# Cross-attention and routed experts: the context loaded turned, keys and values of a quad made in four pieces

## The edit

The context comes from the host as (64, batches, 77), so the features lie on partitions, and a load goes straight into ctxT, which now has two buffers; the transposes, their tile and the copy out of PSUM go. The keys are made in phases 0 and 1 and the values in phases 2 and 3, two batches in each. For the first quad, phase 1 makes all keys and phase 2 all values. The counts on the semaphores double accordingly. In SyncE's list the load of a later context moves behind the key transfers and waits for the values product that last reads its buffer.

```diff
-    KV, DC = ctx_in.shape[1:]
+    DC, _, KV = ctx_in.shape
-        ctx_rows = sb("ctx_rows", [KV, 2, CB, DC + 1])
-        ctxT = sb("ctxT", [DC + 1, CB * KV])
+        ctxT = sb("ctxT", [DC + 1, 2, CB * KV])
...
+        def quad_piece(k, phase):
+            if isinstance(k, int) and k < 0:
+                return (phase == 1, 0, CB, 2) if phase in (1, 2) else None
+            first = phase % 2 * (CB // 2)
+            return phase < 2, first, first + CB // 2, phase % 2 + 1
...
             def load_ctx(c, u):
                 if c >= 2:
-                    sp.wait_ge(ctxT_ps, c - 1)
-                src = ctx_in[c * CB:(c + 1) * CB]
-                sp.dma_start(ctx_rows[:, u, :, 0:DC], src.rearrange("b p d -> p b d")).then_inc(ctx_rows_in[u], 16)
+                    sp.wait_ge(v_ps, 2 * c - 2)
+                sp.dma_start(ctxT[0:DC, u, :], ctx_in[:, c * CB:(c + 1) * CB, :].rearrange("d b k -> d (b k)")
+                             ).then_inc(ctx_in_now[u], 16)
...
             for c in range(QUADS):
                 if c % 2 == 0 and c // 2 + 1 < LOADS:
                     load_x(c // 2 + 1)
+                mask_keys(c, c % 2)
                 if c + 2 < QUADS:
                     load_ctx(c + 2, c % 2)
-                mask_keys(c, c % 2)
                 place_values(c, c % 2)
...
# ScalarE
-                    if phase == 0:
-                        act.wait_ge(ctxT_ps, c + 1)
-                        at(act, v_ps, c)
-                        nc.scalar.activation(ctxT[:, :], misc_ps[0:DC + 1, 0:CB * KV], ACT.Copy).then_inc(ctxT_sb, 1)
-                    if phase == 1:
-                        act.wait_ge(k_ps, c + 1)
-                        at(act, km_in[buf], km_count(buf, pair))
-                        nc.scalar.activation(kst[:, buf, 0, :], misc_ps[:, 0:CB * KV], ACT.Copy).then_inc(kh_done, 1)
+                        if keys:
+                            act.wait_ge(k_ps, 2 * c + pieces)
+                            if j0 == 0:
+                                at(act, km_in[buf], km_count(buf, pair))
+                            nc.scalar.activation(kst[:, buf, 0, now], misc_ps[:, now], ACT.Copy).then_inc(kh_done, new)
...
# VectorE
+                            if keys:
+                                dve.wait_ge(kh_done, 2 * c + pieces)
+                                nc.vector.tensor_tensor(kst[:, buf, 1, now], misc_ps[:, now], kst[:, buf, 0, now].bitcast(F32),
+                                                        ALU.subtract).then_inc(k_done, new)
...
# TensorE
-                    if phase == 0:
-                        pe.wait_ge(ctx_rows_in[buf], pair * 16 + 16)
-                        for j in range(CB):
-                            last = nc.tensor.transpose(misc_ps[0:DC + 1, j * KV:(j + 1) * KV], ctx_rows[:, buf, j, :],
-                                                       ident[0:KV, 0:KV])
-                        last.then_inc(ctxT_ps, 1)
-                    if phase == 1:
-                        if isinstance(k, int) and k < 0:
-                            pe.wait_ge(k_weights_in, 32)
-                        nc.tensor.matmul(misc_ps[:, 0:CB * KV], wk[:, :], ctxT[:, :], start=True, stop=True).then_inc(k_ps, 1)
-                    if phase == 2:
...
+                    if quad_piece(k, phase):
+                        keys, j0, j1, _ = quad_piece(k, phase)
+                        new = 2 if j1 - j0 == CB else 1
+                        now = slice(j0 * KV, j1 * KV)
+                        if keys:
...
+                            nc.tensor.matmul(misc_ps[:, now], wk[:, :], ctxT[:, buf, now],
+                                             start=True, stop=True).then_inc(k_ps, new)
+                        else:
...
+                            for j in range(j0, j1):
+                                last = nc.tensor.matmul(misc_ps[0:KV, j * D:(j + 1) * D], ctxT[:, buf, j * KV:(j + 1) * KV],
+                                                        wv[:, :], start=True, stop=True)
+                            last.then_inc(v_ps, new)
```

More of the change, by code:

```diff
@@ L237, in flamingo @@
         x_in = sem("x_in")
-        ctx_rows_in = [sem(f"ctx_rows_in{u}") for u in range(2)]
+        ctx_in_now = [sem(f"ctx_in_now{u}") for u in range(2)]
         gates_done = sem("gates_done")
@@ L241, in flamingo @@
         bo_scaled = sem("bo_scaled")
-        ctxT_ps = sem("ctxT_ps")
-        ctxT_sb = sem("ctxT_sb")
         k_ps = sem("k_ps")
@@ L441, in mask_keys @@
             def mask_keys(c, u):
-                sp.wait_ge(k_done, c + 1)
+                sp.wait_ge(k_done, 2 * c + 2)
                 if c == 0:
@@ L456, in place_values @@
             def place_values(c, u):
-                sp.wait_ge(v_odd_done, c + 1)
-                sp.wait_ge(v_rows_done, c + 1)
+                sp.wait_ge(v_odd_done, 2 * c + 2)
+                sp.wait_ge(v_rows_done, 2 * c + 2)
                 if c == 0:
@@ L686, in step @@
                     routing_consts(k)
-            pool.wait_ge(k_done, 1)
+            pool.wait_ge(k_done, 2)
             pool.wait_ge(masks_made, 6)
@@ L726, in first_masks @@
             def first_masks():
-                act.wait_ge(k_done, 1)
+                act.wait_ge(k_done, 2)
                 act.wait_ge(masks_made, 6)
@@ L772, in step @@
-                    if phase == 2:
[L773 to L785, removed]
+                    if quad_piece(k, phase):
+                        keys, j0, j1, pieces = quad_piece(k, phase)
+                        new = 2 if j1 - j0 == CB else 1
[6 more added lines that the diff above has]
+                        else:
+                            act.wait_ge(v_ps, 2 * c + pieces)
+                            if isinstance(c, int) and c == 0:
+                                act.wait_ge(masks_made, 9)
+                            if j0 == 0:
+                                at(act, av_done, 8 * c - 8)
+                            rows_ps = misc_ps[0:HI, j0 * D:j1 * D].rearrange("p (a s c) -> p a s c", s=2, c=CT)
+                            nc.scalar.activation(
+                                v_pairs[0:HI, buf, j0:j1, :, 0].rearrange("p b x d c -> p (b x) (d c)"),
+                                rows_ps[:, :, 0], ACT.Copy).then_inc(v_even_done, new)
+                            if j0 == 0:
+                                at(act, v_in[u // CB], (turn + 1) * V_IN)
+                            nc.scalar.activation(
+                                v_rows[0:HI, j0:j1, :, 1].rearrange("p b x c -> p (b x) c"),
+                                rows_ps[:, :, 1], ACT.Copy).then_inc(v_odd_done, new)
@@ L885, in _ @@
         def _(dve):
-            nc.vector.memset(ctx_rows[:, :, :, DC:DC + 1], 1.0).then_inc(masks_made, 1)
+            nc.vector.memset(ctxT[DC:DC + 1, :, :], 1.0).then_inc(masks_made, 1)
             nc.vector.memset(zero_eps[:, 0:1], 0.0).then_inc(masks_made, 1)
@@ L1075, in keys_values @@
                         buf = 1 - u // CB
-                        if phase == 1:
[L1077 to L1085, removed]
+                        if quad_piece(k, phase):
+                            keys, j0, j1, pieces = quad_piece(k, phase)
+                            new = 2 if j1 - j0 == CB else 1
+                            now = slice(j0 * KV, j1 * KV)
+                            if keys:
+                                dve.wait_ge(kh_done, 2 * c + pieces)
+                                nc.vector.tensor_tensor(kst[:, buf, 1, now], misc_ps[:, now], kst[:, buf, 0, now].bitcast(F32),
+                                                        ALU.subtract).then_inc(k_done, new)
+                            else:
+                                dve.wait_ge(v_ps, 2 * c + pieces)
+                                if j0 == 0 and c >= 1:
+                                    dve.wait_ge(v_in[(c - 1) % 2], ((c - 1) // 2 + 1) * V_IN)
+                                nc.vector.tensor_copy(
+                                    v_rows[HI:KV, j0:j1, :, :, :].rearrange("p b x s (c d) -> p (b x s) c d", c=CH),
+                                    misc_ps[HI:KV, j0 * D:j1 * D].rearrange("p (a d c) -> p a c d", d=DK, c=CH)).then_inc(v_rows_done, new)
                 def norms():
@@ L1360, in quad_read @@
                 c, _, phase = quad(k, u, turn)
-                if phase == 0:
[L1362 to L1367, removed]
+                if quad_piece(k, phase):
+                    keys, _, _, pieces = quad_piece(k, phase)
+                    if keys:
+                        pe.wait_ge(k_done, 2 * c + pieces)
+                    else:
+                        pe.wait_ge(v_odd_done, 2 * c + pieces)
+                        pe.wait_ge(v_rows_done, 2 * c + pieces)
             def turn_table(n):
@@ L1452, in step @@
                         quad_read(k - 1, (u - 1) % XB, -1)
-                    if phase == 0:
-                        pe.wait_ge(ctx_rows_in[buf], pair * 16 + 16)
-                        for j in range(CB):
```

(29 more changed lines are left out.)

## What the kernel has to compute

```python
# x: (64, 128, 128)   ctx_512: (64, 77, 64)   all float32; 16 heads of 8; 8 experts, top 2
def xattn(q, kv):                       # q = layernorm(x), kv = ctx_512
    qh = (q @ Wq + bq) -> heads
    kh = (kv @ Wk + bk) -> heads        # Wk: (64, 128)
    vh = (kv @ Wv + bv) -> heads        # Wv: (64, 128)
    attn = softmax(qh @ kh^T / sqrt(8))
    return (attn @ vh) @ Wo + bo
x = x + tanh(g_xattn) * xattn(layernorm(x), ctx_512)
x = x + tanh(g_ffn) * top2_of_8_experts(layernorm(x))     # 128 -> 512 -> 128, gelu
```

## The kernel as it stood

| what | value |
|---|---|
| measured time, median of 3 runs | 676.75 us (675.2 to 676.76) |
| the profiled execution's own time | 675.13 us |
| span of its profile | 673.4 us |
| TensorE (PE) busy | 633.1 us, 94% |
| VectorE (DVE) busy | 502.6 us, 75% |
| ScalarE (ACT) busy | 466.4 us, 69% |
| GpSimd (POOL) busy | 445.4 us, 66% |
| PE's share of the chain that ended last | 81% |

### Its profile

The page is one execution under the profiler, slowest core; times in us unless marked ns, Lnnn a source line. Parts: engine busy times, 40 slices in busy tenths (PEclk is TensorE's granted clock), DMA queues, the critical chain, the costliest instruction groups (busy, mean ns, idle before and its releaser), DMA issues.

```text
span 673.4 us, 20731 instructions
## 1 busy us (share of the span) xinstructions
PE 633.1 (94%) x6078; PEld 550.2 (82%) x6078; DVE 502.6 (75%) x1815; ACT 466.4 (69%) x1206; POOL 445.4 (66%) x572
## 2 busy tenths in 40 slices
PE   4999999999999999999999988999999999999991
PEld 2777877777777777778778768899999999999991
DVE  5567678898887777777888776777766666677886
ACT  3466667777777777777777767766545555578887
POOL 6334444357776777776677777777777777666663
PEclk9999999999999999999999999999999999999996
DMA  5122461172252322322112522345323333366788
GB/s 116 23 55 48 125 175 23 23 186 44 44 111 48 75 46 42 73 47 47 35 36 44 89 61 69 84 108 124 104 80 90 86 90 87 89 182 177 199 240 256
DMA packets 108329, 61.96 MB, mean 92 GB/s; under 512 B 62546, under 2 KB 97748, under 8 KB 108244
## 3 DMA queue, kind: packets, MB, share of 16 engines
q1 hardware_dynamic: 99024, 42.96, 28.8%
q0 software_dynamic: 8768, 17.86, 8.0%
q10 hardware_dynamic: 452, 0.15, 0.1%
HBM read 30.33 MB, written 24.07 MB: 81 GB/s over the span
## 4 chain that ended last, share of the span: by engine, by line
PE 81%; DVE 8%; issue 6%; ACT 3%; DVEq 1%; POOL 0%; ACTq 0%; POOLq 0%
PE pair_ps L1577 16%; PE pair_ps L1424 7%; PE av_ps L1441 7%; PE s_ps L1414 6%; PE s_ps L1391 5%; PE s_ps L1561 4%; PE s_ps L1562 4%; PE s_ps L1563 4%; PE av_ps L1438 4%; PE misc_ps L1506 4%; PE misc_ps L1467 3%; PE pair_ps L1484 3%; PE misc_ps L1508 2%; PE misc_ps L1544 2%; PE pair_ps L1428 2%
## 5 line engine op out<-in xcount | busy, mean ns | idle before, releaser
L703 POOL DMA_INDIRECT expert_out<-late,row_now x142 | 150.8, 1062 | 55.7 <-issue 36.9
L681 POOL DMA_INDIRECT routed<-soon x128 | 129.8, 1014 | 33.5 <-issue 31.7
L857 ACT ACTIVATE late<-s_ps,late 128x256 f32<-128x256 f32 x284 | 111.2, 475 | 58.6 <-PE s_ps L1563 58.4
L1577 PE MATMUL pair_ps<-late 128*128 128x128 f32 x1136 | 138.2, 275 | 0.3 <-ACT late L857 0.3
L1577 PEld LDWEIGHTS pair_ps<-late 128*128 128x128 f32 x1136 | 132.8, 192 | 0.6 <-ACT late L857 0.5
L650 POOL TENSOR_TENSOR rstd<-mean_var,half_power 128x2 f32<-128x2 f32 (+1 forms) x69 | 49.2, 713 | 113.6 <-DVE mean_var L1106 112.4
L962 DVE TENSOR_REDUCE mx<-s_ps 128x8 fp32r<-128x616 f32 x128 | 102.2, 799 | 14.2 <-PE s_ps L1391 12.4
L759 ACT ACTIVATE soon<-pair_ps 128x512 f32<-128x512 f32 x128 | 76.4, 597 | 39.1 <-PE pair_ps L1424 36.9
L1561 PE MATMUL s_ps<-km 128*128 128x256 f32 x284 | 86.7, 305 | 0.0
L1424 PE MATMUL pair_ps<-ident,soon 128*128 128x128 f32 x512 | 81.3, 282 | 0.7 <-ACT soon L759 0.7
L1562 PE MATMUL s_ps<-km 128*128 128x256 f32 x284 | 80.7, 284 | 0.0
(11 more groups left out here) (208 smaller groups left out, 1455.5 us busy)
## 6 DMA issues: line engine op xcount, KB each, us to landing
late<-routed SPq DMA_DIRECT2D x71, 129.0 KB
soon<-expert_out SPq DMA_DIRECT2D x16, 512.0 KB, 4.8
km<-kst SPq DMA_DIRECT2D x248, 19.2 KB
xs<-in_x SPq DMA_DIRECT2D x8, 512.0 KB
arena<-in_L_ffn_W SPq DMA_DIRECT2D x2, 2048.0 KB, 10.1
out_x<-xs SPq DMA_DIRECT2D x16, 256.0 KB, 3.9
expert_out<-late,row_now POOLq DMA_INDIRECT x142
soon<-v_rows SPq DMA_DIRECT2D x128, 3.2 KB
```

The source lines that it names most:

```text
L681: nc.gpsimd.indirect_dma_start(out=routed, out_offset=bass.IndirectOffsetOnAxis(ap=nrow[:, d, c, D + 1:D + 2].bitcast(I32), axis=0), in_=n ...
L703: nc.gpsimd.indirect_dma_start(out=expert_out, out_offset=bass.IndirectOffsetOnAxis(ap=row_now[:, u, s_:s_ + 1], axis=0), in_=yb[:, u, s_, ...
L857: nc.scalar.activation(hT[:, v, c, :], st_ps[:, v, c // 2, (c % 2) * TILE:(c % 2 + 1) * TILE], ACT.Gelu_apprx_tanh, bias=wbuf[:, v, O_B1 + ...
L1577: last = nc.tensor.matmul(pair_ps[:, u % 2, s_ * D:(s_ + 1) * D], hT[:, u % 2, c, s_ * 128:(s_ + 1) * 128], wbuf[:, u % 2, O_W2 + c * D:O_ ...
```

## A guess before measuring

TensorE, busy 355.67 of 364 us, was taken to set the pace. Transposes 6.2 us, fourth-step wait 1 us and start 1 us sum to 8.2 us, less 0.7 us for handshakes: 669.2 us, range 666 to 673.5.

## Timing with the edit

| | before | after |
|---|---|---|
| measured time, median | 675.91 us (673.36 to 677.42) | 670.52 us (669.86 to 674.3) |
| the profiled execution's own time | 675.13 us | 670.22 us |
| span of its profile | 673.4 us | 668.5 us |

What follows compares the result with a forecast made beforehand.

Steps and rivals of the forecast that it cites:

- The step that failed: Steady part, TensorE: removing the four context transposes saves 0.41 us for each of 15 quads, 6.2 us, nearly in full.
- The step that was far too small: Fourth step of each quad, without a piece before: work now covers some of 8.3 us of idle time, 1 us gained.
- The size of the cut: Key product cut in two: 0.36 us for a half against 0.72 us whole, so the split costs nothing.
- The start: Kernel start: the chain loses the 0.42 us ScalarE copy and the transposes' turn, 1 us gained.
- The side on which it could have failed: VectorE: 32 newly loaded steps each hold TensorE 0.4 us, 12.8 us back, about 682 us; slower by over 0.3%: 0.07.

## Looking back

### Why the prediction was right in the time and wrong in its main step

The predicted 669.2 us and the measured 670.5 us agree, but by luck: two terms were wrong in opposite directions. A *quad* is four steps of TensorE's loop, one batch each; the traces are compared over 48 steps in the middle, 12 quads.

- **What the gain is.** In this loop a step that has no piece of key or value work can't get shorter than other engines let it: its scores wait for ScalarE's exponentials, and if they start earlier, TensorE stands later in the step behind VectorE. Before, the fourth step of each quad had no piece and wasted that time, and the third carried all values. The change removes 0.41 us of transposes from a quad and at the same time moves half of the keys and half of the values into steps in which TensorE would wait otherwise. Neither half of this explains the result by itself. With the context loaded turned and keys and values left whole the kernel took 676.7 us (1.001 of the kernel before, 0.9991 to 1.0029); with the old load and only the values cut 674.5 us (0.9973); with the turned load, the values cut and the keys whole 673.6 us (0.9955); with the whole change 670.5 us (0.9931). Over the 48 steps of the traces they save 0.65, 0.87, 2.75 and 3.79 us.
- **The step that failed: 0.41 us for each of 15 quads, 6.2 us, which was to come off nearly in full because TensorE was busy 355.67 of 364 us.** With the transposes gone and their step left empty, the time from the last transpose of weights to the scores fell by 0.25 us, not 0.41, since the scores then waited for the exponentials. Of these, 0.09 us was lost ahead of the next keys and 0.11 us behind VectorE's copy. About 0.05 us a quad stayed, 0.8 us in 15 quads. A busy share of 98% didn't mean that TensorE set the length of every step; it set that of the long ones. What the transposes are worth depends on the order of the count: put back into the finished change, as four transposes that nobody reads, they cost 0.22 us a quad, or 3.3 us in 15 quads, still about half of what was predicted.
- **The step that was far too small: 1 us for the fourth step's wait.** With the turned load, cutting the values saves 2.10 us in 48 steps, 0.18 us a quad or 2.6 us in 15 quads, though TensorE has more to do. Cutting the keys as well saves 1.04 us there, 1.3 us in 15 quads; the prediction gave it nothing. Counted in this order 0.8, 2.6 and 1.3 us make the 4.7 us of 15 quads. With the transposes left in, cutting both is worth only 1.18 us in 48 steps, 1.5 us in 15 quads: about half of the 3.79 us is there only when both are done.
- **The other limit, VectorE.** With whole pieces and the first maxima taken over 39 of 77 keys the kernel took 672.4 us instead of 676.7, and the time that TensorE stands behind VectorE's copy fell from 5.26 to 1.68 us in 48 steps, which became 3.40 us shorter. So that wait is shown by a run. The wait for ScalarE's exponentials is read from the trace, which names them in 22 of 24 empty steps; no run shortened them.
- **The size of the cut: a key half was put at 0.36 us after the query projection of 128 columns.** It takes 0.46 us, so that the two cost 0.92 us for 0.72. The two whole-versus-half pairs give a fixed part, as an estimate: 0.72 us for 308 columns and 0.46 for 154 leave 0.20 us a piece for the keys, and 1.03 for four batches and 0.59 for two leave 0.15 us for the values. The query projection was a poor measure. One reason may be that the matmul behind it follows in the same bank, while the keys are followed by the scores; that wasn't tested for the keys.
- **The start: 1 us was expected to be gained, 0.2 us was lost.** The first scores start at 17.52 us instead of 17.30. The memset of the row of ones, now 616 elements on one partition, takes 0.57 us instead of 0.07, and VectorE's long memsets behind it and the first subtraction of the keys (7.79 us instead of 7.14) come later. The half key product ahead of the first scores, 0.81 us instead of 1.33 for the whole one, gives most of that back. ScalarE's table load of 1.28 us, now between the first key product and its copy, looked like the cause and wasn't: with the load moved ahead the copy started at 6.00 us instead of 7.25 and the query projection stayed at 15.08 us. The page "ScalarE: Activation LUTs" of the Trainium skill, section "What ACT_TABLE_LOAD costs", gives a load about 1283 ns, and the trace agrees; the 1380 ns of drain that it adds for a switch of sets don't appear here, where the copy follows the first load by 0.01 us.
- **The side on which it could have failed: VectorE with a piece in all four steps.** It was feared that each of 32 newly loaded steps would hold TensorE for 0.4 us. VectorE has 6.6 us more work between 36 and 400 us (288.73 to 295.32 us), and TensorE stands only 0.24 us longer behind its copy in 48 steps (3.95 to 4.19 us). The pieces lie behind the first maxima and that copy in VectorE's list, so a small piece in each step doesn't delay them much.
- **How strong the evidence is.** The four idle transposes in the first step of the finished change (673.7 us, 0.9971) cost 0.22 us a quad, four times what removing them brought with the step left empty. That shows that their price depends on what else the step holds. It isn't the full 0.35 to 0.4 us that was expected of them: they take 0.31 us in a row with the keys, the distance from the last transpose of weights to the scores grows by 0.28 us, and a shorter wait behind VectorE's copy gives 0.06 us back.
- **The part of the time that the pieces don't explain.** From the first to the ninth scores the kernels took between 45.3 and 49.5 us: 47.78 us before, 45.68 us in the change, 47.13 us in the same kernel with the early table load. So 2.1 us of the 4.9 us between the two profiled executions lie there, and some 0.8 us goes back behind the 48 steps. The traces show what differs: at first TensorE's instructions take longer (the scores 1.15 us instead of 0.70), with a granted clock of 1.00 in the rows throughout, and the step in which that ends is not the same. The third scores, at 30.8 us, were the first fast ones before; with the old load and the values cut the third, at 32.55 us, still took 0.78 us, and with the turned load and whole pieces the second, at 24.76 us, were fast already. Whether that belongs to a kernel or changes from run to run isn't known, as there is one trace of each. So a single total can't separate parts of less than about 1.5 us, and the 48 steps behind were used for that.
- **What stays open.** In the hardware loop the key product of the whole pieces started some 0.15 us later than in the steps that are written out, and the trace says only that it waited for issue. Whole keys behind a step that has the transposes don't show it in the same loop; which instruction of TensorE's queue takes that time wasn't tried.

The page "Perfetto Trace Analysis" of the Trainium skill, section "Optimizing Scalar/DVE Operations", says: "If Scalar/Vector aren't saturated, but are causing bubbles on other engines, breaking up instructions may allow work to be completed sooner." Here the instructions of ScalarE and VectorE for the keys and values were broken up together with TensorE's pieces, and the steps got shorter though VectorE's total grew by 6 us; no run breaks them up alone, so this case doesn't test the sentence.

### What to carry to other kernels

In a pipeline of steps, look at the length of each step and at the waits of the short ones before pricing a removal by an engine's busy share: work taken out of a step that then waits for others is worth little, and the same work is worth more where the step still holds something. Move work from the long steps into the waits of the short ones, and pay for the cut with its fixed part (here 0.15 to 0.20 us a piece); remove and spread together, since here the removal alone was worth 0.65 us in 48 steps, the spreading with the transposes left in 1.18 us, and both 3.79 us. When an estimate comes out right, still test its largest term alone.

### What the runs showed of the hardware that wasn't expected

- A memset of 616 elements on one partition took 0.57 us on VectorE, one of 8 elements on each of 77 partitions 0.07 us, and one of 2496 on each of 128 partitions 2.14 us: the first two write 616 elements each, so here the length along one partition counted and not the number of elements.
- What a piece costs depended on what follows it. Half of the values (two batches) takes 0.59 us to the scores behind it (209.86 to 210.45), and 0.50 us where the routing counts come next. In the kernel after:

```profile
215.69 0.66 PE L1478 MATMUL misc_ps<-wv,ctxT 65*77 65x128 f32 x4
216.19 0.20 PE L1411 MATMUL s_ps<-chosen,before 128*128 128x72 bf16 x1
```

  What stands ahead counts too: half of the keys takes 0.46 us behind the transposes of the weights and 0.40 us behind four transposes into its own bank (223.91 to 224.31 in the kernel with idle transposes).
- Taking 0.32 us out of one VectorE instruction per batch (0.80 to 0.48 us, the second worked out from the mean of 640 ns of both forms) made the 48 steps 3.40 us shorter, though in the same kernel with full maxima TensorE was busy for 350.58 of the 364 us from 36 to 400 us.
